# V of the next chunk in two other places of VectorE's stage, channel-mix weights loaded by kind, weights' flag tested early in stage 1

## The edit

VectorE makes V's first half after `wkv_bb` and its second half after `b_center3`. The first two steps of `wkv_aa` are now `wkv_new`, and `b_res` stands between them and the scan. The weights of the channel mix are loaded in two transfers a piece, one for W_cm and one for W_cp, each with its own semaphore; the W_cm load waits for the `b_cm` that last read the slot. The flag's reduction is made at the start of the table work of stage 1, its product on TensorE after `a_kvr` and the flag itself before `pass_part(3, 2)`.

```diff
-        wcs = sb("wcs", [P, 2, 2, 2 * C])
+        wcs = sb("wcs", [P, 2, 2, 2, C])
...
-            def load_s(n, i):
+            def by_kind(i):
+                return w_cs[i].rearrange("p (m k x) -> p k m x", m=2, k=2)
+
+            def load_m(n, i):
+                if i >= 2:
+                    after(eng, b_pe, f"cm{i - 2}", n)
+                else:
+                    after(eng, b_pe, f"cm{i + 2}", n - 1)
+                eng.dma_start(wcs[:, i % 2, 0], by_kind(i)[:, 0]).then_inc(ld_m[i % 2], 16)
+
+            def load_q(n, i):
                 if i >= 2:
                     after(eng, b_pe, f"cp{i - 2}", n)
                 else:
                     after(eng, b_pe, f"cp{i + 2}", n - 1)
-                eng.dma_start(wcs[:, i % 2].rearrange("p m x -> p (m x)"), w_cs[i]).then_inc(ld_s[i % 2], 16)
+                eng.dma_start(wcs[:, i % 2, 1], by_kind(i)[:, 1]).then_inc(ld_q[i % 2], 16)
...
+            def wkv_new(n, p):
                 after(eng, a_act, "ef2", n)
                 eng.tensor_tensor(cur(e2[:, 0]), cur(e2[:, 0]), cur(vw[:]), ALU.mult).then_inc(*a_vec.step("ev"))
                 eng.tensor_copy(e2[:, 0, :, 0], aw[:, :, NT]).then_inc(*a_vec.step("ac"))
+
+            def wkv_aa(n, p):
                 after(eng, a_vec, "ac", n)
...
                 if second:
+                    gather_flag()
                     pass_part(3, 0)
...
                     a_mix(n, 0)
-                if A and more(n):
-                    g_v(n + 1, 0)
                 if A:
                     a_mix(n, 1)
...
                 if second:
+                    set_flag()
                     pass_part(3, 2)
                 if A:
                     wkv_bb(*a)
+                if A and more(n):
+                    g_v(n + 1, 0)
                 if B:
                     b_relu(n - 1, 3)
...
                 if A:
+                    wkv_new(*a)
+                if B:
+                    b_res(*b)
+                if A:
                     wkv_aa(*a)
...
-                if B:
-                    b_res(*b)
+                if A:
+                    wkv_gap(*a)
+                if B:
+                    b_center3(*b)
                 if A and more(n):
                     g_v(n + 1, 1)
-                if A:
-                    wkv_gap(*a)
-                if B:
-                    b_center3(*b)
...
                     pass_part(4, 4)
-                    set_flag()
...
+                eng.wait_ge(ld_q[i % 2], 32 * n + 16 * (i // 2 + 1))
                 for j in range(2):
...
                     a_kvr(*a, 2)
+                if isinstance(n, int) and n == 1:
+                    eng.wait_ge(w_nz, NPIECE + 2)
+                    mm(bank[0][:, 0:1], mean_w[:], flag[:, NPIECE:NPIECE + 1], True, True).then_inc(fl_sum, 1)
                 if B:
                     b_cm(n - 1, 1)
```

More of the change, by code:

```diff
@@ L250, in build @@
         ld_0 = sem("ld_0")
-        ld_s = [sem("ld_s0"), sem("ld_s1")]
+        ld_m = [sem("ld_m0"), sem("ld_m1")]
+        ld_q = [sem("ld_q0"), sem("ld_q1")]
         ld_p = [sem(f"ld_p{i}") for i in range(RING)]
@@ L466, in stages @@
                 if has("B", n) and not (isinstance(n, int) and n == 1):
-                    load_s(n - 1, 0)
-                    load_s(n - 1, 1)
+                    load_m(n - 1, 0)
+                    load_m(n - 1, 1)
+                    load_q(n - 1, 0)
+                    load_q(n - 1, 1)
                 if isinstance(n, int) and n == 2 and lows:
@@ L471, in stages @@
                 if has("C", n) and lows:
-                    send_low(n - 2, c_pe.steps[:c_pe.steps.index("h21")])
+                    send_low(n - 2, c_pe.steps[:c_pe.steps.index("k7")])
                 if has("B", n):
-                    load_s(n - 1, 2)
+                    load_m(n - 1, 2)
+                if has("C", n) and lows:
+                    send_low(n - 2, ["k7"])
+                if has("B", n):
+                    load_m(n - 1, 3)
+                if has("C", n) and lows:
+                    send_low(n - 2, ["h20"])
+                if has("B", n):
+                    load_q(n - 1, 2)
                 if has("C", n) and lows:
@@ L477, in stages @@
                 if has("B", n):
-                    load_s(n - 1, 3)
+                    load_q(n - 1, 3)
                 if has("D", n):
@@ L490, in _ @@
             load_a(0)
-            load_s(0, 0)
-            load_s(0, 1)
+            load_m(0, 0)
+            load_m(0, 1)
+            load_q(0, 0)
+            load_q(0, 1)
             stages(0, 0)
@@ L1209, in wkv_bb @@
                 eng.tensor_scalar(cur(e1[:, 0]), cur(e1[:, 1]), 0.0, None, ALU.min).then_inc(*a_vec.step("mx"))
-            def wkv_aa(n, p):
+            def wkv_new(n, p):
                 after(eng, a_act, "ef2", n)
@@ L1333, in d_out, with gather_flag @@
                                          ALU.mult).then_inc(*d_vec.step("o"))
-            def set_flag():
+            def gather_flag():
                 eng.wait_ge(w_nz, NPIECE)
@@ L1342, in set_flag @@
                                   ALU.not_equal).then_inc(w_nz, 1)
+            def set_flag():
                 eng.wait_ge(fl_sum, 1)
@@ L1442, in stages @@
                     pass_part(2, 4)
-                if B:
-                    b_res(*b)
-                if A and more(n):
-                    g_v(n + 1, 1)
                 if A:
@@ L1450, in stages @@
                     b_center3(*b)
+                if A and more(n):
+                    g_v(n + 1, 1)
                 if second:
@@ L1604, in b_cm @@
                     after(eng, b_vec, f"k{2 * i - 3}", n)
-                eng.wait_ge(ld_s[i % 2], 32 * n + 16 * (i // 2 + 1))
+                eng.wait_ge(ld_m[i % 2], 32 * n + 16 * (i // 2 + 1))
                 for h in range(2):
                     for c in range(CT):
-                        last = mm(bank[MIX[i % 2]][:, h * TOK:(h + 1) * TOK], wcs[:, i % 2, h, c * P:(c + 1) * P], xn2[:, c],
+                        last = mm(bank[MIX[i % 2]][:, h * TOK:(h + 1) * TOK], wcs[:, i % 2, 0, h, c * P:(c + 1) * P], xn2[:, c],
                                   c == 0, c == CT - 1)
@@ L1622, in b_cp @@
                         first = i == 0 and j == 0
-                        last = mm(bank[S_CP][:, h * TOK:(h + 1) * TOK], wcs[:, i % 2, j, C + h * P:C + (h + 1) * P],
+                        last = mm(bank[S_CP][:, h * TOK:(h + 1) * TOK], wcs[:, i % 2, 1, j, h * P:(h + 1) * P],
                                   kk[:, i % 2, j], first and h == 0, i == 3 and j == 1, skip_group_check=True)
@@ L1763, in stages @@
                     b_mean3(*b)
-                if isinstance(n, int) and n == 1:
-                    eng.wait_ge(w_nz, NPIECE + 2)
-                    mm(bank[0][:, 0:1], mean_w[:], flag[:, NPIECE:NPIECE + 1], True, True).then_inc(fl_sum, 1)
                 ffn("y0", "y1", "y2")
```

## What the kernel has to compute

```python
V = exp(log_dA[:, :, None] * arange(256)); h = 2 * einsum('chn,hnl->chl', x_complex * B, V).real   # token kernel
# attn(h), an RWKV block:
k, v, r = split(layernorm(h) @ W_tm, 3); each = each * tm + h_prev * (1 - tm)
y = wkv(time_decay, time_first, k, v)          # recurrence over time with a running max
x1 = h + sigmoid(r) * y
kk = layernorm(x1) @ W_cm * cmk + x1_prev * (1 - cmk)
attn = x1 + sigmoid(mix of layernorm(x1)) * (relu(kk)**2 @ W_cp)
h = layernorm(h + attn)
# ffn(h), weights times scales:
g = silu(h @ w1) * (h @ w2); g = gelu(g @ h1); g = gelu(g @ h2); out = layernorm(h + g @ w3)
```

## Baseline

| | |
|---|---|
| time, median of 3 runs | 2523.51 us (2521.92 to 2527.24) |
| profiled execution: its own time | 2526.51 us |
| its span | 2524.7 us |
| granted TensorE clock, mean | 0.967 |
| TensorE (PE) busy | 2296.3 us, 91% |
| VectorE (DVE) busy | 1781.4 us, 71% |
| ScalarE (ACT) busy | 1470.5 us, 58% |
| GpSimd (POOL) busy | 1070.9 us, 42% |
| DMA issues wcs<-w_cs | 128 of 512 KB, 4.1 us from issue to landing |

### Profiler output for the unedited kernel

The page is one execution under the profiler, slowest core; times in us unless marked ns, Lnnn a source line. Parts: engine busy times, 40 slices in busy tenths (PEclk is TensorE's granted clock), DMA queues, the critical chain, the costliest instruction groups (busy, mean ns, idle before and its releaser), DMA issues.

```text
span 2524.7 us, 41233 instructions
## 1 busy us (share of the span) xinstructions
PE 2296.3 (91%) x15268; PEld 2106.4 (83%) x15268; DVE 1781.4 (71%) x3259; ACT 1470.5 (58%) x2705; POOL 1070.9 (42%) x1298
## 2 busy tenths in 40 slices
PE   8349999999999999999999999999999999999997
PEld 3338888889888888988898888889888888888887
DVE  5776777777777777777777777777777777777632
ACT  7335665555666565556655665665556566656544
POOL 1113544444444444444444444444444445444333
PEclk9578999999999999999999999999999999999998
DMA  7111111111111111101111110111111011111100
GB/s 235 43 33 57 34 38 46 46 46 29 38 34 38 46 46 46 41 27 39 33 46 46 46 45 22 46 31 41 46 46 46 25 43 33 38 46 38 38 22 9
DMA packets 93917, 110.36 MB, mean 44 GB/s; under 512 B 57872, under 2 KB 70288, under 8 KB 93712
## 3 DMA queue, kind: packets, MB, share of 16 engines
q1 hardware_dynamic: 90544, 96.13, 13.1%
q10 hardware_dynamic: 3168, 11.54, 1.5%
HBM read 95.05 MB, written 12.58 MB: 43 GB/s over the span
## 4 chain that ended last, share of the span: by engine, by line
PE 58%; DVE 13%; issue 11%; POOL 7%; DMA 6%; ACT 5%; DVEq 0%; POOLq 0%; ACTq 0%
PE bank L1471 32%; PE wide L1471 27%; DMA wcs<-w_cs 6%; POOL ha L595 4%; ACT L668 2%; DVE Vt L1138 1%; ACT gt L828 1%; DVE kk L1271 1%; DVE vw L1175 1%; DVE e L1213 1%; POOL kk L587 1%; DVE kk L1274 1%; DVE e L1220 1%; DVE x L1284 1%; DVE V L1134 1%
## 5 line engine op out<-in xcount | busy, mean ns | idle before, releaser
L595 POOL TENSOR_TENSOR ha<-gt,ha 128x256 fp32r<-128x256 f32 x512 | 433.5, 856 | 791.9 <-ACT gt L828 457.0
L1471 PE MATMUL wide<-ha,W_h 128*128 128x256 f32 x4096 | 546.5, 286 | 7.7 <-POOL ha L595 7.6
L1471 PE MATMUL wide<-hb,W_h 128*128 128x256 f32 x4096 | 546.2, 289 | 3.4 <-POOL hb L595 3.4
L1471 PEld LDWEIGHTS wide<-hb,W_h 128*128 128x128 f32 x4096 | 514.6, 190 | 12.5 <-POOL hb L595 4.1
L1471 PEld LDWEIGHTS wide<-ha,W_h 128*128 128x128 f32 x4096 | 508.8, 188 | 18.3 <-POOL ha L595 13.2
L668 ACT ACT_TABLE_LOAD x295 | 378.5, 1283 | 5.3
L1471 PE MATMUL bank<-hx,W 128*128 128x256 f32 x2048 | 320.3, 304 | 11.2 <-DVE gt L1306 8.7
L1471 PE MATMUL bank<-xn,wcs 128*128 128x256 f32 x1024 | 252.9, 390 | 70.6 <-DVE vw L1175 47.7
L1471 PEld LDWEIGHTS bank<-hx,W 128*128 128x128 f32 x2048 | 284.1, 202 | 24.6 <-DVE gt L1306 13.9
L1471 PEld LDWEIGHTS bank<-xn,wcs 128*128 128x128 f32 x1024 | 187.1, 192 | 111.8 <-DVE vw L1175 59.8
L828 ACT ACTIVATE gt<-wide,prm 128x256 f32<-128x256 f32 x512 | 246.4, 481 | 38.8 <-POOL hb L595 21.5
(11 more groups left out here) (233 smaller groups left out, 3414.4 us busy)
## 6 DMA issues: line engine op xcount, KB each, us to landing
wcs<-w_cs SPq DMA_DIRECT2D x128, 512.0 KB, 4.1
st<-h ACTq DMA_DIRECT2D x16, 512.0 KB, 4.5
cin<-c_in SPq DMA_DIRECT2D x64, 128.0 KB, 2.8
out<-hres SPq DMA_DIRECT2D x32, 256.0 KB, 4.4
tpq<-tg_later SPq DMA_DIRECT2D x4, 896.0 KB, 4.2
pq<-tpq SPq DMA_DIRECT2D x64, 52.0 KB, 2.4
st<-w ACTq DMA_DIRECT2D x6, 512.0 KB, 5.5
pq<-tpq SPq DMA_DIRECT2D x64, 32.0 KB, 2.2
```

Of the source, the lines that this page charges most:

```text
L595: eng.tensor_tensor(split_to(u, 1), gt[:, u % 2], split_to(u, 0), ALU.subtract).then_inc(*c_pool.step(f"l{u}"))
L1471: return eng.matmul(out_, w, x, start=start, stop=stop, **kws)
```

## Forecast, written ahead of the run

TensorE was taken to set the pace in mid-run. Per stage 1.6 + 0.3 + 0.3 + 0.7 - 0.6 = 2.3 us, about 30 stages 69 us, plus 6 us for the flag, 75 us: 2448 us, range 2420 to 2487.

## Measured

Change in run time: -3.5%.

| | time, median (us) | ratio to the kernel before, 95% interval |
|---|---|---|
| before, runs beside it | 2525.36 (2521.92 to 2527.24) | |
| changed kernel | 2435.78 (2434.81 to 2436.25) | 0.9646, 0.9630 to 0.9663 |

The account below looks back on a forecast made before the run.

Parts of the forecast that it names:

- The wait for the v rows: TensorE's wait before the second channel-mix product, while VectorE makes V of group 0; nearly all of 1.6 us a stage goes.
- The wait for the weights: TensorE's wait before the fourth channel-mix product, until the second back-product releases the whole slot; 0.33 us goes.
- V in its new place: V of group 0 ahead of VectorE's last relu: needs some 3 us, so that relu ends about 0.9 us late.
- new wait of 0.6: TensorE wait of 0.6 us expected from the late last relu, after the back-product ahead hides about 0.3 us.
- The way to the slower side: V's place and later scan delay VectorE, new wait 3 us, GELU waits stay: 2545 us; chance of slower 0.05.
- The order behind the last relu: Residual and third centering before scan and V of group 1: squares 2 us sooner, gains 0.3 and 0.7 us a stage.
- 0.32 us wait at the third variance: TensorE wait at 1287.86, said to go because sum and square come some 2 us earlier.
- 0.82 us wait at the late FFN step: TensorE wait at 1294.44, said to go for the most part since ScalarE gets through its table loads sooner.
- The early flag: Flag tested early frees TensorE's queue once, in stage 1; 6 us, a guess.

## Afterwards

### Why the prediction was right, and where its steps missed

The prediction was 2448 us (2420 to 2487), faster with a chance of 0.92. Measured were 2435.78 us against 2525.36 before. The direction and the range held; the gain was 89.6 us where 75 were forecast. The main cause is two waits of TensorE that are gone. One stood in front of the second of the four channel-mix products, for VectorE's v rows: moving V of group 0 alone took 49.8 us off. The other stood in front of the fourth product, for its weights: loading by kind (W_cm and W_cp in transfers of their own) alone took 45.6 us off. Per stage these are 1.86 and 1.37 us, 3.23 together. The kernel with both, the early flag and the old order of VectorE's steps behind the last relu has a stage shorter by 3.25 us. With that old order the two gains simply add.

- **The wait for the v rows, forecast at 1.6 us a stage.** Right. The second product starts 1.78 us sooner after the k, v, r product (5.18 against 6.96 us). The 0.16 us over the idle time of 1.62 is what a wait costs beside its own length, and the product behind it takes 1.89 us without the wait and 1.99 with it. Putting V of group 0 back into the changed kernel cost 38.6 us.
- **The wait for the weights, forecast at 0.3 us a stage.** This step went wrong by size. It took the 0.33 us of one stage. The mean was 0.50, the start of the fourth product moved by 0.77, and the loads alone brought 1.37. The rest lies downstream. VectorE's last relu follows the fourth product, while GpSimd's FFN split beside it doesn't; without the wait a copy of 64 elements behind the relu starts just ahead of that split, not just behind. It takes 0.22 us instead of 0.75, and the third centering, the sum of squares and the third variance (TensorE's product for the norm behind the channel mix) each come 0.53 to 0.54 us sooner. That the copy is the cause is read from two traces; it wasn't tried by itself. In the changed kernel the loads are worth less: with the weights loaded whole again it took 24.7 us more, 0.64 us a stage, for there the new order behind the last relu keeps the third variance from waiting all the same.
- **V in its new place, forecast at 3 us, with a new wait of 0.6 us.** Too high. V takes 2.13 us there, where GpSimd has nothing to do for 10.9 us. In its old place, beside GpSimd's splits, it took 3.25. The last back-product (the relu's result times W_cp) waits some 0.16 us of the 0.6 (the group of 16 takes 4.01 us, not 3.85). The way to the slower side, in which V's new place costs 3 us a stage, was not seen; its 0.8 us in each of 30 stages make 2547 us, where 2545 was written.
- **The order behind the last relu, forecast at 1.0 us a stage (0.3 and 0.7).** Wrong in sign beside the other parts. The 0.32 us wait at the third variance did go, but it is also absent with the old order once the loads are by kind. Residual and centering were to bring the squares 2 us sooner; between the two orders the centering starts 0.96 us sooner, the squares are summed 0.41 us sooner, and the third variance starts only 0.05 us sooner. The 0.82 us wait at the late FFN step (one of the last products of a stage, fed by GELU and GpSimd) was to shrink and grew to 0.99: the token product came 0.16 us earlier, and the GELU chain of ScalarE and GpSimd that feeds the step hardly moved. With the old order put back the kernel took 2427.40 us, 8.4 less, and a stage 69.98 us, not 70.25. The granted clock fell to 1.2 GHz in 13 of 20 stages with the new order and in 2 of 20 with the old. Stages without a fall take 69.99 and 69.95 us, so the falls are nearly all of what the new order costs. Why the clock falls in one stage and not in the next stays open: the wait ahead of it is 1.0 us in the changed kernel and 0.82 in the kernel before, which falls in 7 of 19 stages, and with V of group 0 put back it is 1.0 us again and the clock falls in none of 20. Where the weights are loaded whole, the new order does help, by 0.48 us a stage (70.89 against 71.37).
- **The early flag, forecast at 6 us once.** The traces show 4.4 us at stage 2; the timed ratios, 0.9647 with the flag back and 0.9646 without, don't tell the two apart.

So the total came close partly by luck, because errors cancelled: the loads brought 1.1 us a stage more than forecast, the new wait 0.4 less, and the order behind the last relu cost 0.27 where 1.0 had been counted as gain.

The Trainium skill, "SBUF — State Buffer", section "SBUF: two separate sides", says that VectorE and GpSimd share one pair of SBUF ports as an exclusive lock: a VectorE operation in a two-port mode, or one with two SBUF inputs against a GpSimd operation that reads SBUF, holds it for the whole instruction or is blocked until the GpSimd operation ends. The trace agrees: V's sum takes 1.10 us beside GpSimd's splits and 0.69 us where GpSimd is idle. The copy takes 0.75 against 0.22 us, and in the kernel before it ends at 1279.05 us, 0.08 behind the GpSimd split that had started ahead of it (1277.91 to 1278.97).

### What to carry to other kernels

Where one engine is 90% busy, walk through its waits in one stage and add a little to each for the new start, but take the length from the mean of many stages, not from one. Then ask what each removed wait does to the phase of VectorE against GpSimd: the same operations cost 2.13 or 3.25 us by where they stand. A reorder that takes away a wait which another part of the change takes away anyway may leave only its cost: the order behind the last relu was worth 0.48 us a stage with the weights loaded whole and cost 0.27 with the loads by kind. So each part of a bundle is worth timing alone and taken out of the whole.

### What the runs showed of the hardware

- VectorE's small copy (128x64, float32) took 218 ns ahead of a GpSimd operation and 750 ns (medians) when it started behind one, by 0.39 us in one stage. The scan of 576 elements had a median of 1353 ns in the changed kernel and 1780 ns in the kernel before, where it mostly runs beside one of GpSimd's splits. GpSimd pays too: its eight splits took 6.96 us with V beside them and 5.85 us without.
- The granted clock can fall in some stages of a steady loop and not in others. The changed kernel's stages took 69.97 to 70.00 us with a full clock and 70.02 to 70.60 us with a short fall to 1.2 GHz behind the same wait of 1.0 us. With VectorE's steps behind the last relu in their old order it fell in 2 of 20 stages and not in 13.
- Weight transfers of half the size (256 KB, not 512) and shorter packets landed in 3.4 us against 4.1. The kernel with the loads by kind alone needed more packets for the same bytes (145119 against 93917) and was 45.6 us faster all the same.
